# Selecting experts' tokens beside the last tile, loading weights into the scans' buffers, and finishing the sums in two halves

**Trace summary.** One profiled execution on the slowest core, in us unless ns is written; L12 is line 12 of the kernel. 1 busy time (PEld: TensorE's weight loads), 2 busy tenths in 40 slices (PEclk: granted clock), 3 DMA queues, 4 the chain that ended last, 5 costly groups with the idle time before them and its releaser, 6 DMA issues. The chain is left out here.

```text
span 2413.6 us, 22825 instructions
## 1 busy us (share of the span) xinstructions
PE 1709.2 (71%) x5716; PEld 665.8 (28%) x5716; DVE 1923.0 (80%) x2445; ACT 1292.9 (54%) x2050; POOL 1877.0 (78%) x634
## 2 busy tenths in 40 slices
PE   5777869686878777777878787868686875341770
PEld 2222323232322222222323232323232221110770
DVE  2059998989899899989899999999989899956102
ACT  2246565656565656566666666565656564530211
POOL 0049898988888888898989888898989898950656
PEclk9887989898898989898989898989898895665885
DMA  3084524344444434343434342525243343302852
GB/s 100 19 233 88 125 65 119 84 106 97 105 98 105 89 98 100 82 102 91 99 87 114 88 115 68 133 50 133 65 117 85 96 98 96 88 18 95 301 143 71
DMA packets 135466, 245.16 MB, mean 102 GB/s; under 512 B 25536, under 2 KB 77514, under 8 KB 135232
## 3 DMA queue, kind: packets, MB, share of 16 engines
q1 hardware_dynamic: 129472, 233.83, 38.9%
q0 software_dynamic: 5888, 10.29, 1.8%
HBM read 78.92 MB, written 31.13 MB: 46 GB/s over the span
## 5 line engine op out<-in xcount | busy, mean ns | idle before, releaser
L797 DVE TENSOR_TENSOR_SCAN h<-pa,carry,bq 128x512 f32<-128x512 f32 x1024 | 1264.0, 1266 | 145.6 <-ACT pa L660 142.7
L925 POOL TENSOR_TENSOR h<-h,c_rep 128x2048 f32<-128x2048 f32 x256 | 1158.2, 4534 | 151.4 <-DVE carry L802 151.4
L660 ACT ACTIVATE pa<-rep,neg_a 128x512 f32<-128x512 f32 x1024 | 693.0, 686 | 452.9 <-DVE h L797 450.1
L393 PE MATMUL pp<-xnt,w_c 128*128 128x512 f32 x1024 | 525.2, 656 | 75.6 <-ACT xs L572 50.8
L918 POOL TENSOR_TENSOR bq<-rep,b_rep 128x2048 f32<-128x2048 f32 x96 | 434.3, 4524 | 81.5 <-DVE h L797 78.3
L371 PE MATMUL py<-h,blk 128*32 128x512 f32 x2048 | 315.3, 687 | 184.0 <-DVE gate L808 133.1
L783 DVE TENSOR_TENSOR bq<-rep,pb 128x2048 f32<-128x2048 f32 x160 | 361.8, 2262 | 24.1 <-PE pb L428 24.1
L419 PE MATMUL pp<-xs,w_dtx 128*128 128x512 f32 x512 | 263.7, 647 | 86.4 <-DVE du L726 74.9
L393 PEld LDWEIGHTS pp<-xnt,w_c 128*128 128x128 f32 x1024 | 198.1, 205 | 369.0 <-issue 247.2
L400 PE MATMUL pp<-xnt,w_res 128*128 128x512 f32 x256 | 145.4, 695 | 72.6 <-DVE du L726 43.7
L419 PEld LDWEIGHTS pp<-xs,w_dtx 128*128 128x128 f32 x512 | 94.7, 197 | 232.9 <-issue 108.3
(11 more groups left out here) (157 smaller groups left out, 1572.4 us busy)
## 6 DMA issues: line engine op xcount, KB each, us to landing
rep<-du SPq DMA_DIRECT2D x1024, 128.0 KB, 2.4
c_rep<-bc_scratch SPq DMA_DIRECT2D x64, 256.0 KB, 4.7
combine_scratch<-zeros SPq DMA_DIRECT2D x16, 520.0 KB, 7.4
xt<-in_L_attn_x_dram SPq DMA_DIRECT2D x16, 512.0 KB, 3.6
b_rep<-bc_scratch SPq DMA_DIRECT2D x64, 128.0 KB, 3.4
xo<-in_L_attn_x_dram SPq DMA_DIRECT2D x16, 512.0 KB, 3.6
out_dram<-z SPq DMA_DIRECT2D x16, 512.0 KB, 3.0
hidden_scratch<-late SPq DMA_DIRECT2D x16, 512.0 KB, 3.3
```

The source lines that it names most:

```text
L393: mm = pe.matmul(pp[:], w_c[:, k, tap, m * P:(m + 1) * P], xnt[:, k, tap:tap + T], start=(n == 0 and tap == 0), stop=(n == 3 and tap == 3))
L660: act.activation(pa[:, decay_bank(t), :], rep[:, c % 2, t % 4, 0, :], ACT.Exp, scale=neg_a[:, a_column(t):a_column(t) + 1]).then_inc(s_exp, 1)
L797: v.tensor_tensor_scan(h[:, quad % 4, t % 4, :], pa[:, decay_bank(t), :], bq[:, quad % 2, t % 4, :], carry[:, par, t:t + 1], ALU.mult, ALU ...
L925: pool.tensor_tensor(h[:, quad % 4], h[:, quad % 4], c_rep[:, par, quad % 4, :].unsqueeze(1).broadcast_to((P, 4, T)), ALU.mult).then_inc(s ...
```

**Old kernel.**

- median of 3 runs: 2428.15 us (2423.95 to 2430.22)
- profiled execution: 2415.26 us, span 2413.6 us
- VectorE busy: 1923.0 us (80%)
- GpSimd busy: 1877.0 us (78%)
- TensorE busy: 1709.2 us (71%)
- ScalarE busy: 1292.9 us (54%)
- last scan of a tile: up to about 2140 us
- last logits' store issued: 2182.94 us
- first expert's product: from 2246.47 us
- HBM read and written: 78.92 MB and 31.13 MB

**Task.**

```python
x = x + layernorm(mamba(layernorm(x)))
x = x + layernorm(ffn(layernorm(x)))

def ffn(h):                                     # b = 2, s = 4096, d = 256, e = 16, cap = 64
    probs = softmax((silu(h @ router_w1) @ router_w2).transpose(0, 2, 1), axis=-1)   # over the tokens
    weights, idx = top_k(probs, cap)            # per batch and expert
    weights = weights / (weights.sum(-1, keepdims=True) + 1e-9)
    inp = h[idx]                                # b, e, cap, d
    y = (silu(inp @ w1) * (inp @ w2)) @ w3      # d_ff = 512
    return zeros(b, s, d).at[idx].add(y * weights[..., None])
```

**Modification.** The logits of all but the last tile of each batch (four segments of 896) are loaded during the last scan. Their rounds are placed in slots of the step after the last scan, in which VectorE also serves the last tile. The candidates of the last tile are all its 512 logits, so the second ranking goes over 32 rows of 768. Weights of five experts are loaded into the buffers of the scans as soon as the scans are over, the others at the start of the second block, in a ring of 11. x1 is stored a second time, beside the hidden rows, so that one gather brings both. The sums of the experts 0 to 7 are gathered after their eight adds, normed beside the later experts and stored; those of 8 to 15 follow after the last add, and their stores come after those of the first half.

```diff
+EARLY = (2, 3, 4, 5, 10, 11, 12, 16, 27, 28, 29, 30, 31, 32, 33, 44, 45, 46, 47, 48, 49, 50, 51, 52)
+EARLY_TOKENS = 54
+EARLY_EXP = 3
+EARLY_LOAD, WEIGHTS_LOAD, EARLY_STORE = 40, 3, 62
...
-    hid_dram = nc.dram_tensor("hidden_scratch", [B * S, DM], F32, kind="Internal").ap()
+    late_s = S - T
+    width = SEGS * CAP + T
+    hid_dram = nc.dram_tensor("hidden_scratch", [B * S, 2 * DM], F32, kind="Internal").ap()
...
+        sel.segment = late_s // SEGS
+        sel.room = sb("room", [P, ROOM * EXPERT])
+        sel.xt = sb("xt", [P, SUB * DM])
+        sel.lg = sel.xt[:, 0:sel.segment]
+        sel.cand = sel.xt[0:R, 0:width]
...
-        rep = sb("rep", [P, 2, 4, 2, T])
+        rep = sel.room[:, 16 * T:32 * T].rearrange("p (c j k t) -> p c j k t", c=2, j=4, k=2)
...
                         sp.dma_start(outf[bass.ds(rows(j, par), T), :].rearrange("(s p) d -> p s d", p=P), z[:]).then_inc(d_x1, 16)
+                        sp.dma_start(hid_dram[bass.ds(rows(j, par), T), DM:].rearrange("(s p) d -> p s d", p=P), z[:]).then_inc(d_x1, 16)
...
+                        if has_cur and not has_next and t == EARLY_LOAD:
+                            sp.wait_ge(d_lg, 16 * (TILES - 2))
+                            sp.wait_ge(s_pp, NU * (TILES - 1) + KC)
+                            for g in range(SEGS):
+                                sp.dma_start(sel.lg[R * g:R * (g + 1), :],
+                                             lg_dram[:, g * sel.segment:(g + 1) * sel.segment]).then_inc(d_early, 16)
+                        if has_prev and not has_cur and t == WEIGHTS_LOAD:
+                            sp.wait_ge(s_sum, QUADS * TILES)
+                            for e in range(FIRST_LOADED):
+                                for w, to in zip((w1, w2, w3), expert_views(sel.room[:, e * EXPERT:(e + 1) * EXPERT])):
+                                    sp.dma_start(to, w[e].rearrange("(c p) f -> p c f", p=P)).then_inc(sel.d_wt[e], 16)
+                        if has_prev and not has_cur and t == EARLY_STORE:
+                            sp.wait_ge(s_seg, 1)
+                            sp.wait_ge(s_mass, 1)
+                            for g in range(SEGS):
+                                sp.dma_start(sel.cand[:, g * CAP:(g + 1) * CAP], sel.best[R * g:R * (g + 1), :]).then_inc(sel.d_cand, 16)
+                            for g in range(SEGS):
+                                sp.dma_start(sel.masses[:, g:g + 1], sel.mass[R * g:R * (g + 1), :]).then_inc(sel.d_mass, 16)
+                            sp.wait_ge(s_tok, 1)
+                            for g in range(SEGS):
+                                sp.dma_start(table[:, g * CAP:(g + 1) * CAP], sel.token[R * g:R * (g + 1), :]).then_inc(sel.d_tab, 16)
...
+                sp.wait_ge(d_lg, 16 * TILES)
+                sp.dma_start(sel.cand[:, SEGS * CAP:], lg_dram[:, S - T:S]).then_inc(sel.d_last, 16)
...
+                def early(t):
+
+                    if t in EARLY:
+                        n = EARLY.index(t)
+                        r, kind = divmod(n, 3)
+                        eight = sel.best[:, 8 * r:8 * r + 8]
+                        if n == 0:
+                            v.wait_ge(d_early, 16 * SEGS)
+                        if kind == 0:
+                            atleast(v, s_ks, 2 * r)
+                            v.max(eight, sel.lg).then_inc(s_ks, 1)
+                        if kind == 1:
+                            v.wait_ge(s_ks, 2 * r + 1)
+                            if r == 0:
+                                v.tensor_scalar(sel.negm[:], sel.best[:, 0:1], -1.0, None, ALU.mult).then_inc(s_negm, 1)
+                            found = v.max_index(sel.place[:, 8 * r:8 * r + 8], eight, sel.lg)
+                            if r == CAP // 8 - 1:
+                                found.then_inc(s_seg, 1)
+                        if kind == 2 and r < CAP // 8 - 1:
+                            if r == 0:
+                                v.wait_ge(s_mass, 1)
+                            v.match_replace(sel.lg, eight, sel.lg, TAKEN).then_inc(s_ks, 1)
...
                         if has_prev:
                             post(t, i - 1, 1 - par)
+                        if has_prev and not has_cur:
+                            early(t)
...
                 ins.then_inc(s_sel, 1)
+                constants()
...
+    HALF = E // 2
+    LOOK = 6
...
+                for e in range(FIRST_LOADED, E):
                     if e >= RING:
                         sp.wait_ge(s_o, e - RING + 1)
...
                 for e in range(E):
+                    if e + LOOK < E:
+                        take(e + LOOK)
                     pool.wait_ge(s_y, e + 1)
                     if e > 0:
                         pool.wait_ge(d_add, 16 * e)
+                    if e == HALF:
+                        for first in range(HALF):
+                            gather(first)
+                        for g in range(2):
+                            pool.wait_ge(d_cb[g], 16 * 4)
+                    add(e)
+                    if e == 13:
+                        inverse(0)
+                    if e == 14:
+                        inverse(1)
+                        store(0)
+                        store(1)
+                for e in range(2, 5):
+                    store(e)
                 pool.wait_ge(d_add, 16 * E)
+                for e in range(HALF, E):
+                    gather(e)
+                for e in range(5, HALF):
+                    store(e)
+                inverse(2)
+                inverse(3)
+                for e in range(HALF, E):
+                    store(e)
                 pool.wait_ge(d_fin, 16 * E)
```

More of the change, by code:

```diff
@@ L29 @@
 CW = DM + 4
+R = 2 * E
+SEGS = 4
+TAKEN = -3.0e38
+EXPERT = 2 * KC * DFF + FC * DM
+RING, ROOM = 11, 8
+FIRST_LOADED = 5
 AHEAD = 2
@@ L97, in a_column, with expert_views @@
     return 16 * (t % 4) + 4 * (t // 16) + t // 4 % 4
+class Selection:
+    pass
+def expert_views(flat):
+    one = KC * DFF
+    return (flat[:, 0:one].rearrange("p (k f) -> p k f", k=KC), flat[:, one:2 * one].rearrange("p (k f) -> p k f", k=KC),
+            flat[:, 2 * one:].rearrange("p (k f) -> p k f", k=FC))
 def atleast(eng, sem, value):
@@ new lines, in sandwich @@
+        sel.xt = sb("xt", [P, SUB * DM])
+        sel.lg = sel.xt[:, 0:sel.segment]
+        sel.cand = sel.xt[0:R, 0:width]
+        sel.best = sb("best", [P, CAP])
+        sel.place = sb("place", [P, CAP], U32)
+        sel.placef = sb("placef", [P, CAP])
+        sel.token = sb("token", [P, CAP], U32)
+        sel.mass = sb("mass", [P, 1])
+        sel.negm = sb("negm", [P, 1])
+        sel.seg0 = sb("seg0", [P, 1])
+        sel.second = sb("second", [P, 1])
+        sel.first_row = sb("first_row", [P, 1])
@@ new lines, in sandwich @@
+        sel.ramp = sb("ramp", [R, R])
+        sel.row_base = sb("row_base", [R, 1])
+        sel.of_batch = sb("of_batch", [R, B])
+        sel.pick = sb("pick", [R, E])
+        sel.masses = sb("masses", [R, SEGS + 1])
+        sel.d_wt = [sem(f"expert_loaded_{r}") for r in range(RING)]
+        sel.d_cand, sel.d_mass, sel.d_last, sel.d_tab = (sem("candidates_loaded"), sem("masses_loaded"), sem("last_logits_loaded"),
+                                                         sem("table_stored"))
@@ new lines, in constants @@
+                def constants():
+                    done = 0
+                    for g in range(SEGS):
+                        v.memset(sel.seg0[R * g:R * (g + 1), :], float(g * sel.segment))
+                    v.tensor_reduce(sel.second[:], ident[:].rearrange("p (g r) -> p g r", r=R)[:, :, E:R], AX.XY, ALU.add)
+                    v.tensor_tensor(sel.pick[:], ident[0:R, 0:E], ident[0:R, E:2 * E], ALU.add)
+                    for b in range(2):
+                        v.tensor_reduce(sel.of_batch[:, b:b + 1], ident[0:R, b * E:(b + 1) * E], AX.X, ALU.add)
+                    v.memset(sel.ramp[:, 0:1], 0.0).then_inc(s_pre, 1)
+                    v.wait_ge(s_pre, 1)
+                    v.tensor_scalar(sel.first_row[:], sel.second[:], float(S), sel.seg0[:], ALU.mult, ALU.add)
+                    v.tensor_scalar(late_f[:, 0:1], sel.second[0:R], float(S), float(S - T), ALU.mult, ALU.add).then_inc(s_pre, 1)
+                    done = 2
+                    for k in range((R - 1).bit_length()):
+                        w = 2 ** k
+                        v.wait_ge(s_pre, done)
+                        v.tensor_scalar(sel.ramp[:, w:2 * w], sel.ramp[:, 0:w], float(w * sel.width), None, ALU.add).then_inc(s_pre, 1)
+                        done += 1
+                    for k in range((T - 1).bit_length()):
+                        w = 2 ** k
+                        v.wait_ge(s_pre, done)
+                        v.tensor_scalar(late_f[:, w:2 * w], late_f[:, 0:w], float(w), None, ALU.add).then_inc(s_pre, 1)
+                        done += 1
+                    v.wait_ge(s_pre, done)
+                    v.tensor_copy(late_u, late_f).then_inc(s_late, 1)
```

(111 more changed lines are left out.)

277 lines of the change are left out of this document (113 added, 164 removed).

**Predicted.** The prediction took VectorE to bound the scans, and VectorE's selection, then GpSimd's indirect transfers, the time after; gains of 21, 2 and 18 us less 3 us make about 38 us: 2390 us, range 2376 to 2404 us.

**Outcome.** Run time went down by 1.7%.

The changed kernel takes 2385.99 us (median of 4, 2385.12 to 2389.62), the kernel before 2429.05 us beside it (2423.95 to 2430.22). The ratio is 0.983 with a 95% interval of 0.9812 to 0.9847, so the change gains 43 us, or 1.7%.

The account below looks back on a forecast made before the run.

Parts of the forecast that it names:

- The selection: After the last scan: segment rounds hidden beside the last tile, 23 steps over 768 elements left; net gain about 21 us.
- The tail: After the last add: 44 us of gathers and stores shrink to about 26 us; net gain 18 us.
- The adds: First add to first gather after the adds: 96 us, 3 more, less about 5 from fewer issues; net gain 2 us.
- Fewer requests ahead of the first add: GpSimd before the first add: five fewer issues give about 5 us, counted within the 2 us gain of the adds.
- The scans: Doubled x1 stores in the scans, with constants in the prologue, may cost 3 us.
- The strongest way to a slower kernel: Second x1 store delays every tile's replicating loads by 3 us, 48 us over 16 tiles, ending at 2438 us; slower 0.03.

Follow-up runs that it names:

- the early selection alone: Changed kernel with one-piece tail, weights loaded as in the kernel before, x1 gathered by itself per expert, eight experts' hidden rows gathered in advance: 2400.44 us, ratio 0.9893.
- the weights on the old schedule: Changed kernel with one-piece tail, four experts' weights loaded at the second block's start, the others from the first transpose on: 2395.43 us, ratio 0.9875.

**Why the prediction was right in its sum, and which of its steps missed.**

The main cause of the gain is the selection that runs beside the last tile. With the early selection alone the kernel took 2400.4 us against 2426.9 us before (ratio 0.9893, interval 0.9876 to 0.9909): 26 us, of 43 us for the whole change. With the other parts kept, and the steps over the segments put back behind the last logits, it took 2419.2 us, 33 us more than the whole change. The two figures differ because the change also enlarges the ranking that stays on the path, from 256 to 768 elements, which only pays once the other steps are hidden: with both on the path the row numbers came 10.9 us later than in the kernel before.

**The selection, forecast at 21 us: right, with 2 us more than forecast.** The prediction took one step over 768 elements to cost 0.96 us, from the two sizes before, and 23 of them 22 us; the steps took 0.93 to 0.95 us, and from the first maximum to the spread 23.6 us passed. It allowed 2 us for logits that come later; they came 2.1 us later. The row numbers are known 73.1 us after the last scan instead of 96.3: 23.2 us. What came on top was not in the sum: from the issue of the last logits' store to the first maximum behind it 3.7 us pass instead of 6.7. Of these 3 us, 2.3 us lie in the load between them, which now brings 32 rows of 512 logits and not 128 rows of 1024. The Trainium skill (VectorE: DVE Perf Modes, "The TRN2 errata — SBUF-src ops pay a fixed extra latency per instruction") has a VectorE instruction cost a fixed part and, where no faster mode applies, one 0.96 GHz cycle per element. The trace agrees on the form: 1228 ns at 1024, 949 ns at 768 and 415 ns at 256 elements make 1.06 ns per element and 0.14 us fixed. So a longer row is cheap against another round.

**The tail, forecast at 18 us: right as a row, nothing in net.** From the first gather behind the last add to the last store it went from 44.0 to 26.0 us, as forecast. But with the gathers, norms and stores put back in one piece (one tail) the kernel took 2385.2 us against 2386.0 us with the halves. The gathers between the eighth and the ninth add hold the next add up by about 12 us, and five stores of the first half stand ahead of the last add and between it and the first gather. The stretch of the adds grows from 86.1 to 100.8 us, by 14.7 us, and eats the shorter tail but for 2.3 us in the traces, which the medians do not confirm.

**The adds, forecast at a gain of 2 us: the step that missed.** From the first add to the first gather behind the last one the prediction put 5.9 us on each of the first eight adds, 14 us on the gathers between and 4.1 to 4.6 us on each of the others, 96 us in all; it was 100.8 us. The first eight took 48.4 us (6.1 us each) and the gathers 12.3 us, near the forecast, but the last eight took 40.1 us instead of 33 to 37. What was left out there are the first half's stores: the last add comes 6.8 us after the one before it instead of about 4.6, behind two of them, and three more follow it ahead of the first gather, which comes after 5.8 us instead of 4.1. The sum counted the three stores that remain for the tail, and these five nowhere. Together with the start of the first add it forecast 2 us less from the row numbers to the tail. The traces show 131.2 us: 2.7 us more than the 128.5 us of a second trace of the kernel before, and 8.5 us more than the 122.7 us of the first, from which the forecast was worked out.

That the 5.9 us came out near is in part luck: it was an average of two rates, and the sum did not say what sets them. With one tail and the weights on the old schedule an add takes 7.9 to 8.6 us while weights are loaded, and 4.6 to 4.9 us once they are in. The new schedule leaves five experts to be loaded beside the products instead of twelve, and beside those an add takes 5.3 to 7.9 us. With the old schedule and one tail the kernel took 2395.4 us, with the new one and one tail 2385.2 us (ratios to the kernel before 0.9875 and 0.9837, taken in two sets of runs): about 9 us by the ratios, 6.3 us behind the last scan in the traces, all of it in the stretch of the adds. What counts is that the loads are over before most of the adds run. That five experts are loaded as early as the last tile is of no account: with all of them loaded from the start of the second block on it took 2384.9 us. The Trainium skill (DMA: Bandwidth & Descriptors, "SWDGE vs HWDGE vs iDMA") says that transfers issued by GpSimd and those issued by SyncE or ScalarE come in different queues of each DMA engine, which takes turns between them. The trace agrees with it: an add is not held until the loads are done, it takes about 1.8 times as long beside those of the old schedule.

**Fewer requests ahead of the first add, forecast at about 5 us within the adds: the size at the medians, but not the way there.** With the weights on the old schedule and one tail the kernel took 2400.4 us with x1 gathered by itself and eight experts gathered in advance, and 2395.4 us with hidden row and x1 gathered at once and six in advance. The prediction put five fewer issues at about 5 us, and GpSimd issues them 1.25 us apart. But in these two traces the first add comes 10.6 us earlier, more than five issues explain, and the adds behind it, slowed by the loads, give part of that back. A stall of the engines, told in the last section, is shorter in the second of the two kernels. Against the first trace of the kernel before, which has no such stall, the first add of the changed kernel comes no earlier behind the row numbers (30.4 us after them, 30.2 before). So the agreement in size is luck as far as the runs show.

**The scans, forecast at a loss of 3 us: none found.** The strongest way to a slower kernel was that the second store of x1 delays every tile. With one tail, which stores x1 twice, the last scan ended at 2142.3 us, in the second trace of the kernel before at 2142.0 us, and with the early selection alone, which stores it once, at 2143.1 us. Tiles follow each other at 126.3 us with and without the second store.

So the sum of 38 us met a gain of 43 us by the medians (37 to 46 us by the interval), and of 40.0 us behind the last scan by the changed kernel's trace and the second one before: 23.2 us to the row numbers, a loss of 2.7 us from there to the tail, and 19.5 us from the tail's first gather to the end. The adds came out 5 us worse than forecast, the selection 2 us and the tail 1.5 us better, and the 3 us set aside for the scans were not needed. Part of this nearness is luck. In the first trace before, from which the forecast was worked out, the part behind the last scan is 5.9 us shorter than in the second, chiefly for want of the stall; compared with that trace, the gain there is 34.1 us where the terms gave 41, and the adds came out 10.5 us worse.

**What to carry to other kernels.**

A serial chain on an engine that idles in the gaps of an earlier stage is worth nearly its whole length when it is moved there: here 36.2 us of steps, load and transfers, compared with the same kernel with them put back, brought the row numbers 34.1 us forward. A larger final ranking is a fair price, since a step grows by only 1.06 ns per element. Cutting a tail in two by work that the same queue must do inside the chain ahead of it moved time here and saved none: read both stretches, not the shorter one. Loads that share the DMA with a chain of small dependent transfers should be over before most of the chain runs: loading five experts beside it instead of twelve gave about 9 us here, and loading the first five still earlier gave nothing.

**What was not expected of the hardware.**

In seven of the eight traces read here the engines stall around the first two experts. In the second trace of the kernel before TensorE's products of the second expert, which wait for nothing that the profile shows, come one by one (timeline; idle before in brackets, and "remote" where the profile names no instruction or transfer that ended the wait):

```profile
2261.12 0.27 PE L1299 MATMUL pv<-tT,w2s 128*128 128x128 f32 x1 [1.72 <-issue]
...
2271.66 1.64 PE L1299 MATMUL pv<-tT,w2s 128*128 128x128 f32 x6 [0.34 <-issue]
2271.76 0.69 DVE L1182 TENSOR_TENSOR act<-act,pv 128x512 f32<-128x512 f32 x1 [30.28 <-remote]
2271.85 0.60 ACT L1253 ACTIVATE act<-pg 128x512 f32<-128x512 f32 x1 [17.33 <-remote]
```

VectorE had its operands when the first expert's products ended at 2255.5 us, and started 16 us later, in the same moment as ScalarE and TensorE. The first trace of before has no such gap (there VectorE's first gate came at 2253.36 us, right after the products), and its first add came 19.8 us after the first product instead of 28.0.

The stall was long in the two kernels in which GpSimd issues eight experts' requests in advance. In the kernel before it is the one above; with the early selection alone VectorE waited 29.7 us in this way, and the first add came 29.6 us after the first product. With six in advance the first add came 18.4 to 19.2 us after it, with the DMA full (old schedule of the weights, 18.8 us) as with it half idle (one tail, 18.4 us). In all seven traces with the stall, ScalarE resumed 2.3 to 3.9 us after GpSimd's run of requests ended, as at 2271.85 us after 2268.1 with the kernel before, at 2249.95 after 2246.0 with the selection alone, at 2241.40 after 2239.1 with one tail. This points to GpSimd's run of requests rather than to the load of the DMA, but no run took it away, and the first trace of before has the same run of requests without the stall; the cause stays open. A load of the engines' code is not seen in it either: from 2255 to 2275 us of the second trace before, the DMA carried packets of the two data queues alone. The stall is likely to be part of what the joint gather of hidden row and x1 gains.
